# Routing operations set between the pieces of the last block steps, and one coded payload per tile, half of it made on GpSimd

## The edit

It sets the routing operations of a step between the pieces of the block's work of that step, on all four engines, where before they stood behind them in one lump. It makes one payload per tile, a number whose exponent tells the tile and whose fraction tells the row, in place of two: ScalarE makes it for the first two tiles of a chunk and GpSimd for the other two, and the table's matmuls have 128 columns in place of 256. The matmuls of the second half of a chunk come one step after those of the first. The side rows (weights and mask) get a buffer for each chunk in place of a ring of four, the mask is written there as bf16 by VectorE, GpSimd subtracts the maximum, and ScalarE's exponential runs once per chunk. A gathered row is 225 numbers in place of 257. The table, the positions and the counts move to other PSUM banks.

```diff
-SIDE = 2 * E + 1
+SIDE = E + E // 2 + 1
...
-        d_fwd, d_back, d_lg, d_tab, d_pos, d_fold = ps[0], ps[1], ps[2], (ps[3], ps[5]), ps[4], ps[2]
-        d_cnt = ps[4][:, TPC * E:TPC * E + E]
+        d_fwd, d_back, d_lg, d_tab, d_fold = ps[0], ps[1], ps[2], ps[3], ps[2]
+        d_pos, d_cnt = ps[2][:, TPC * E:2 * TPC * E], ps[2][:, 0:E]
         b_tr, b_gu, b_y, b_gate, b_up = ps[0:2], (ps[2], ps[4]), (ps[3], ps[5]), ps[6], ps[7]
         of = lambda s, lag, n: s - lag if 0 <= s - lag < n else None
-        ROUTE = NC + 5
+        ROUTE = NC + 4
...
-                sp.wait_ge(maskf_done, c + 1)
+                sp.wait_ge(mask_done, c + 1)
                 sp.wait_ge(e8_done, c + 1)
                 sp.wait_ge(rden_done, c + 1)
-                sp.dma_start(rows(c, slice(D, D + SIDE)), side[:, c % 4, :, :]).then_inc(side_out[c % 4], 16)
+                sp.dma_start(rows(c, slice(D, D + SIDE)), side[:, c, :, :]).then_inc(side_out, 16)
...
                             pe.wait_ge(hg_done, n * NF + j - 1)
                         pe.matmul(b_h[j % 2][:], k.wf1[:, g % 2, j * P:(j + 1) * P], k.xt[:, at(c)], start=True, stop=True).then_inc(hp_done, 1)
 
-            def c_step(s):
+            def tab_half(c, first):
+                if c == 0:
+                    pe.wait_ge(g2_done, N)
+                pe.wait_ge(hi_hot, c + 1)
+                for j in (first, first + 1):
+                    t = c * TPC + j
+                    if j < 2:
+                        pe.wait_ge(pay_p, 2 * c + j + 1)
+                    else:
+                        pe.wait_ge(pay_t, 2 * c + j - 1)
+                    for g in range(NG):
+                        mm = pe.matmul(d_tab[:, g * P:(g + 1) * P], hot_hi[:, c % 3, j, g * P:(g + 1) * P], pay[:, c % 2, j, g * P:(g + 1) * P],
+                                       start=(t == 0 and g == 0), stop=(t == NT - 1), skip_group_check=True)
+                    mm.then_inc(tab_done, 1)
+
...
+                if (c := of(r, 3, NC + 1)) is not None and c >= 1:
+                    tab_half(c - 1, 2)
+                if (c := of(r, 0, NC)) is not None:
+                    pe.wait_ge(y_done, c + 1)
+                    if c >= 1:
+                        pe.wait_ge(xn_done, c)
+                    else:
+                        pe.wait_ge(qf_done, N)
+                    for j in range(TPC):
+                        mm = pe.transpose(d_fwd[:, j * D:(j + 1) * D], y[:, c % 2, j * D:(j + 1) * D], k.ident[:])
...
+                if (c := of(r, 2, NC)) is not None:
+                    m = mask[:, c, :, :]
+                    pe.wait_ge(const_done, 8)
+                    pe.wait_ge(mask_done, c + 1)
+                    pe.wait_ge(lgc_done, c + 1)
+                    if c >= 1:
+                        pe.wait_ge(cntb_done, c)
+                    for i in range(TPC):
+                        q = TPC - i
+                        mm = pe.matmul(d_pos[:, i * E:TPC * E].rearrange("p (j e) -> p j e", e=E) if i else d_pos, k.ones[:] if i else far_tri[:],
+                                       m[:, i - 1:i, :].to_broadcast([P, q, E]) if i else m, start=i == 0, stop=(c == 0 and i == TPC - 1),
+                                       skip_group_check=True)
...
+                if (c := of(r, 1, NC)) is not None:
+                    pe.wait_ge(zt_done, c + 1)
+                    if c >= 1:
+                        pe.wait_ge(lgc_done, c)
+                        pe.wait_ge(pos8_done, c)
+                        pe.wait_ge(cntb_done, c)
+                    else:
...
-            def d_step(s):
-                if s < NC:
-                    fwd(s)
...
-                if (c := of(s, 2, NC)) is not None:
-                    m = mask[:, c % 2, :, :]
-                    pe.wait_ge(const_done, 6)
...
-                    pe.matmul(d_pos[:, 0:TPC * E], far_tri[:], m.rearrange("p j e -> p (j e)"), start=True, stop=False, skip_group_check=True)
...
-                if (c := of(s, 4, NC)) is not None:
-                    if c == 0:
-                        pe.wait_ge(g2_done, N)
-                    pe.wait_ge(hi_hot, c + 1)
-                    for j in range(TPC):
-                        t = c * TPC + j
-                        pe.wait_ge(pay_p, t + 1)
-                        pe.wait_ge(pay_t, t + 1)
-                        for g in range(NG):
-                            mm = pe.matmul(d_tab[g // 2][:, (g % 2) * 2 * P:(g % 2 + 1) * 2 * P], hot_hi[:, c % 3, j, g * P:(g + 1) * P],
-                                           pay[:, c % 2, j, g, :, :].rearrange("p l w -> p (l w)"),
-                                           start=(t == 0 and g % 2 == 0), stop=(t == NT - 1), skip_group_check=True)
-                        mm.then_inc(tab_done, 1)
...
-            for s in range(FROM + ROUTE):
-                if s < STEPS:
-                    c_step(s)
-                if s >= FROM:
-                    d_step(s - FROM)
+                if (c := of(r, 3, NC)) is not None:
+                    tab_half(c, 0)
 
...
-            pe.wait_ge(diag_done, 2)
+            pe.wait_ge(diag_done, 1)
...
+            def pay_half(c, first):
+                for j in (first, first + 1):
+                    t = c * TPC + j
+                    if j == 0:
...
+                    act.activation(pay[:, c % 2, j, :], hot_lo[:, c % 2, j, :], ACT.Copy, scale=scale[:, t:t + 1]).then_inc(pay_p, 1)
+
+            for s in range(FROM + ROUTE):
+                r = s - FROM
...
+                if (c := of(r, 1, NC)) is not None:
+                    act.wait_ge(back_done, c + 1)
...
+                if (c := of(r, 2, NC)) is not None:
+                    act.wait_ge(pos_done, c + 1)
...
+                if (c := of(r, 3, NC)) is not None:
+                    pay_half(c, 0)
                 if i := item(s, A_W2):
                     n, g, c = i
...
+                if (c := of(r, 1, NC)) is not None:
+                    act.wait_ge(lg_done, c + 1)
...
+                if (c := of(r, 0, NC)) is not None:
+                    act.wait_ge(nmr_done, c + 1)
...
-            def pay_rows(c, j0):
-                for j in (j0, j0 + 1):
-                    t = c * TPC + j
...
-                    act.activation(pay[:, c % 2, j, :, 0, :], hot_lo[:, c % 2, j, :].rearrange("p (g w) -> p g w", w=P), ACT.Copy,
-                                   scale=pplus[:]).then_inc(pay_p, 1)
...
-                if (c := of(s, 3, NC)) is not None:
-                    pay_rows(c, 2)
...
-                for c in (range(QUIET - 1) if s == QUIET else (s - 2,) if QUIET < s < NC + 2 else ()):
-                    act.wait_ge(nm1_done, c + 1)
-                    act.wait_ge(lgc_done, c + 1)
-                    if c >= 4:
-                        act.wait_ge(side_out[c % 4], 16 * (c // 4))
-                    for j in range(TPC):
-                        act.activation(side[:, c % 4, j, 0:E], lg[:, c % 4, j, :], ACT.Exp, bias=nm1[:, c % 4, j:j + 1])
+                for c in (range(QUIET - 1) if r == QUIET else (r - 2,) if QUIET < r < NC + 2 else ()):
+                    act.wait_ge(sub_done, c + 1)
+                    act.activation(side[:, c, :, 0:E], side[:, c, :, 0:E], ACT.Exp)
                     act.wait_ge(d8_done, c + 1)
-                    if c >= 4:
-                        act.wait_ge(den_done, c - 3)
-                    act.activation(e8[:, c % 4, :, :], d8[:, c % 4, :, :], ACT.Exp).then_inc(e8_done, 1)
-
...
+                    act.activation(e8[:, c, :, :], d8[:, c, :, :], ACT.Exp).then_inc(e8_done, 1)
...
-                dve.tensor_scalar(pplus[:], k.iota_pf[:], 1.0, None, ALU.add).then_inc(const_done, 1)
+                dve.tensor_scalar(pplus[:], k.iota_pf[:], float(TILE), None, ALU.add).then_inc(const_done, 1)
+                dve.tensor_scalar(two_i[:], eid_i[:], float(2 ** 22), float(127 * 2 ** 23), ALU.mult, ALU.add).then_inc(const_done, 1)
+                dve.wait_ge(const_done, 7)
+                dve.tensor_scalar(scale[:], two_i[:].bitcast(F32), pplus[:], None, ALU.mult).then_inc(const_done, 1)
...
-            def d_step(s):
-                if (c := of(s, 0, NC)) is not None:
+            for s in range(FROM + ROUTE):
+                r = s - FROM
...
-                if (c := of(s, 2, NC)) is not None:
+                if i := item(s, A_N1):
+                    n, g, c = i
+                    norm_apply(dve, k, L1, n, c)
...
+                if (c := of(r, 2, NC)) is not None:
                     dve.wait_ge(pos8_done, c + 1)
...
-                    dve.wait_ge(const_done, 6)
+                    dve.wait_ge(const_done, 8)
                     if c >= 2:
-                        dve.wait_ge(pay_p, (c - 1) * TPC)
-                        dve.wait_ge(pay_t, (c - 1) * TPC)
-                    shape = [P, TPC * NG, 8, HALF]
+                        dve.wait_ge(pay_p, 2 * (c - 1))
+                        dve.wait_ge(pay_t, 2 * (c - 1))
...
-                if (c := of(s, 1, NC)) is not None:
```

(172 more changed lines are left out.)

258 lines of the change are left out of this document (62 added, 196 removed).

## The computation

```python
# layer 3, the last of it: eight blocks on x (8 x 512 tokens x 128)
x = _layernorm(x + _L1_attn_ref(x, ...))
# layer 4: 64 experts, top 8 of them, capacity 64 tokens each
logits = x @ router_w.T
probs = softmax(logits)
topk_w, topk_ids = top_k(probs, 8)
topk_w = topk_w / sum(topk_w)
onehot = flat_e[:, None] == arange(64)[None, :]
pos = cumsum(onehot, axis=0)[arange(N), flat_e] - 1
valid = pos < 64
idx = where(valid, flat_e * 64 + pos, 64 * 64)
x_buf = zeros(64 * 64 + 1, 128).at[idx].set(x[tok])
g, u = einsum('ecd,edf->ecf', xb, w_gate), einsum('ecd,edf->ecf', xb, w_up)
y = einsum('ecf,efd->ecd', silu(g) * u, w_down)
routed = segment_sum(y[safe] * (flat_w * valid), tok)
x = _layernorm(x + routed + shared(x))
```

## The kernel as it stood

| | |
|---|---|
| median of 3 runs | 1313.57 us (1305.59 to 1313.74) |
| the profiled execution | 1313.29 us |
| its span | 1311.6 us |
| busy, share of the span | TensorE 91%, VectorE 76%, ScalarE 65%, GpSimd 54% |
| granted TensorE clock, mean | 0.951 of full speed |
| chain that ended last, by engine | TensorE 66%, VectorE 4%, GpSimd 3%, ScalarE 2% |

### Profiler output for the unedited kernel

The page is one execution under the profiler, slowest core; times in us unless marked ns, Lnnn a source line. Parts: engine busy times, 40 slices in busy tenths (PEclk is TensorE's granted clock), DMA queues, the critical chain, the costliest instruction groups (busy, mean ns, idle before and its releaser), DMA issues.

```text
span 1311.6 us, 19416 instructions
## 1 busy us (share of the span) xinstructions
PE 1199.7 (91%) x5225; PEld 725.7 (55%) x5225; DVE 999.3 (76%) x3352; ACT 846.2 (65%) x1382; POOL 702.6 (54%) x864
## 2 busy tenths in 40 slices
PE   6999979859999999999999999999999985579867
PEld 5898854424545554545545545545545444448866
DVE  6999945647888888888888888888888757756436
ACT  2444432257877887887887887887887854745335
POOL 4878731234455455455455455455455545657775
PEclk9999989979999999999999999999999996789669
DMA  2000000040002002002002002002000020336553
GB/s 90 2 1 1 2 25 1 0 153 0 1 1 89 1 1 89 1 1 88 1 0 89 1 1 89 1 1 94 1 1 1 1 81 0 66 93 196 164 177 89
DMA packets 41884, 55.60 MB, mean 42 GB/s; under 512 B 9477, under 2 KB 31463, under 8 KB 41776
## 3 DMA queue, kind: packets, MB, share of 16 engines
q1 hardware_dynamic: 34608, 42.01, 10.2%
q0 software_dynamic: 7168, 12.34, 3.3%
HBM read 39.90 MB, written 25.18 MB: 50 GB/s over the span
## 4 chain that ended last, share of the span: by engine, by line
PE 66%; DVE 4%; POOL 3%; ACT 2%; issue 2%; DMA 2%; POOLq 0%; ACTq 0%; DVEq 0%; SPq 0%
PE bank L752 16%; PE bank L778 16%; PE bank L426 5%; PE bank L462 4%; PE bank L795 4%; PE bank L766 4%; PE bank L768 4%; PE bank L770 4%; PE bank L927 1%; PE bank L947 1%; PE bank L935 1%; DMA xt<-contrib,sum_row 1%; PE bank L884 1%; DVE c_third L453 1%; PE bank L892 1%
## 5 line engine op out<-in xcount | busy, mean ns | idle before, releaser
L752 PE MATMUL bank<-xt,wf 128*128 128x512 f32 x512 | 242.5, 596 | 0.1
L958 ACT ACTIVATE c_second<-bank,wf 128x512 f32<-128x512 f32 x256 | 175.7, 687 | 102.7 <-PE bank L752 89.2
L778 PE MATMUL bank<-c_second,wf 128*128 128x512 f32 x512 | 230.3, 592 | 0.0
L453 DVE TENSOR_SCALAR c_third<-bank,c_ln_mv,c_ln_rstd 128x128 f32<-128x128 f32 x512 | 174.7, 404 | 21.0 <-POOL c_ln_rstd L446 20.6
L433 DVE BATCH_NORM_STATS2 c_ln_st<-bank 128x6 f32<-128x128 f32 x512 | 114.0, 285 | 70.1 <-PE bank L426 70.1
L778 PEld LDWEIGHTS bank<-c_second,wf 128*128 128x128 f32 x512 | 97.0, 190 | 120.5 <-issue 120.5
L752 PEld LDWEIGHTS bank<-xt,wf 128*128 128x128 f32 x512 | 92.6, 191 | 93.7 <-issue 92.1
L446 POOL TENSOR_TENSOR c_ln_rstd<-c_ln_var,mhalf 128x4 f32<-128x4 f32 x128 | 132.4, 1034 | 10.0
L1394 POOL TENSOR_TENSOR c_first<-c_first 128x512 f32<-128x512 f32 x64 | 81.1, 1267 | 101.9 <-ACT c_first L979 101.9
L1399 POOL TENSOR_TENSOR c_third<-c_third,xt 128x512 f32<-128x512 f32 x64 | 81.0, 1265 | 75.4 <-ACT c_third L986 75.4
L1407 POOL TENSOR_TENSOR c_third<-c_third,xt 128x512 f32<-128x512 f32 x64 | 81.4, 1271 | 64.9 <-ACT c_third L994 64.9
(11 more groups left out here) (222 smaller groups left out, 2570.0 us busy)
## 6 DMA issues: line engine op xcount, KB each, us to landing
contrib<-zeros SPq DMA_DIRECT2D x32, 512.0 KB, 5.0
c_first<-in_wgu SPq DMA_DIRECT2D x32, 192.0 KB
c_first<-in_wd SPq DMA_DIRECT2D x32, 96.0 KB
wf<-in_w SPq DMA_DIRECT2D x8, 258.0 KB, 3.0
rows<-c_side SPq DMA_DIRECT2D x8, 258.0 KB, 4.3
wf<-in_w SPq DMA_DIRECT2D x8, 256.5 KB, 3.0
xt<-in_xt SPq DMA_DIRECT2D x8, 256.0 KB, 5.2
rows<-base SPq DMA_DIRECT2D x8, 256.0 KB, 4.8
```

The lines of the kernel that those rows point to most:

```text
L453: ts = dve.tensor_scalar(L.xn[:, c % L.ring, j, :], L.fwd[:, j * D:(j + 1) * D], L.mv[:, j, 0:1], L.rstd[:, c % 2, j:j + 1], ALU.subtract, ...
L752: pe.matmul(b_h[j % 2][:], k.wf1[:, g % 2, j * P:(j + 1) * P], k.xt[:, at(c)], start=True, stop=True).then_inc(hp_done, 1)
L778: mm = pe.matmul(b_g[:], k.wf2[:, g % 2, j * D:(j + 1) * D], h[:, c % 2, j, :], start=j == 0, stop=j == NF - 1)
L958: act.activation(h[:, c % 2, j, :], b_h[j % 2][:], ACT.Gelu_apprx_tanh, bias=k.wf1[:, g % 2, FF + j:FF + j + 1]).then_inc(hg_done, 1)
```

## On the chip

New time over old: 0.9846, so faster.

The kernel after took 1290.28 us in the median (1289.25 to 1294.17), the kernel before 1313.46 us beside it. The ratio is 0.9846, with a 95% interval of 0.9815 to 0.9876: faster by 16 to 24 us. The two medians lie 23.2 us apart, more than the middle of that interval; one of the four runs of before took 1305.59 us.

A forecast was written before the change was run, and what follows sets the result against it. VectorE, not TensorE, was taken as busiest where drain meets routing, with part of its 37 us waiting winnable. 1313.6 - 4 (payload, exponential) - 4 (ring) - 8 (interleaving) - 1.5 (end) gave 1296 us, between 1284 and 1309.

The forecast's parts named there:

- What bounds the passage: Where block drain meets routing: VectorE busiest, 82.75 us of 120, losing almost no work; part of its 37 us waiting winnable.
- Interleaving: In the five drain steps, routing operations no longer stand in one lump behind block work; 8 us of waiting taken back.
- Halved payload and single exponential: In the routing, ScalarE sheds about 15 us and GpSimd 12, mostly beside VectorE; counted as 4 us gained.
- The ring of side buffers: In the routing, GpSimd's 8.0 us wait for an earlier chunk's store, with VectorE waiting up to 3.3 us; 4 us gained.
- The end: Half the last chunk's table matmuls move a step earlier and one diagonal product falls away; about 1.5 us gained.
- An expert loop that "stays as it is": The expert loop behind the routing was expected to stay as it is.
- The way to the slower side: Routing between norm pieces holds in-order queues; five drain steps grow 4 us each, ending at 1324 us; slower by over 1%: 0.08.

## Review

### Why the forecast was right, and where its terms were off

The forecast was 1296 us, a gain of 17.5 us as the sum of four terms, with a range of 1284 to 1309 us. The kernel took 1290.28 us, 0.9846 of before, a gain of about 20 us. **The main cause is the interleaving of the routing with the pieces of the block steps.** With it alone undone, so that each step's routing stands in one lump behind its block work, the kernel took 1307.02 us, and the passage from the last full block step to the token list, with which the gathers for the experts can start, took 119.5 us in place of 105.9. The second cause is the single payload: with two payloads again the kernel took 1303.64 us and the passage 112.8 us. With both undone it took 1313.67 us, 1.0016 of before, and the passage 124.8 us, as before.

That the sum came so near is in part luck. The 4 us counted for the side buffers did not come, and interleaving brought 4 to 6 us more than was counted; the two errors nearly cancel. In the two traces 5.3 us of the gain lie outside the passage, where the forecast expected nothing.

- *What bounds the passage.* The forecast said that TensorE does not, that VectorE loses almost no work, and that only part of VectorE's waiting can be won, 37 us of 120. In the main that held: of the 18.9 us that the passage lost, 13.2 were VectorE's idle time. But VectorE's work fell too, from 85.3 to 79.6 us; 2.8 us of that are one-hot tables (`hot_lo`) that took 9.8 us in place of 12.6. And TensorE was nearly as busy as VectorE, 84.0 us of the passage before against 85.3, which the forecast's rows show as well (83.12 us of the 120 against 82.75); in the drain after it is the busiest engine, 45.18 us of 59.11.
- *Interleaving, counted as 8 us.* Right in its kind, too small. In the passage it was worth 12.0 us with two payloads and 13.6 us with one. The forecast looked for it in the five drain steps and held it low because "the norm chains still pass through VectorE and GpSimd in turn". In a lump the routing's norm chain and the block's norm chain stood one behind the other, 7.1 us of one step in which TensorE was idle for 3.2 us; the mixing set them beside each other. VectorE's idle time in the drain fell from 25.0 to 15.1 us. Only 5.1 of the 13.6 us show in the drain; the other 8.5 us are routing that was done in the drain and is missing behind it.
- *Halved payload and single exponential, counted as 4 us.* Of the right size in the passage: the payload was worth 5.3 us in a lump and 6.9 us when interleaved. ScalarE shed 14.8 us in the passage, as forecast, GpSimd 7.4 in place of 12, since one of its payloads took 1013 ns in place of 736. In the measured time the payload was worth 6.7 and 13.4 us (by the ratios to before 7.6 and 11.9). What the time has beyond the passage lies, in one traced execution of each kernel, 4.4 us behind the token list and 2.8 us ahead of the passage; why is not shown.
- *The ring of side buffers, counted as 4 us.* This step failed. Six buffers in the kernel before took away GpSimd's 8.0 us wait for the store, and the time was 0.9991 of before (0.9976 to 1.0005), a gain of 3.1 us at most and perhaps none. With interleaving and payload undone, and the buffers kept, nothing was left of the gain. GpSimd's wait was long, but VectorE behind it waited at most 3.3 us at a time; that most of this was off the path is inferred from the time.
- *The end, counted as 1.5 us.* No run has it alone. In the traces the stretch from the start of the last one-hot table to the token list fell from 7.87 to 6.26 us, which fits.
- *An expert loop that "stays as it is".* The loop's work stayed, its time did not: 145.8 us from the token list to the end before, 142.5 us after. In the first 20 us of it the granted TensorE clock was 0.83 before and 0.91 after, and the first scatter left 17.0 and 15.4 us after the list; from there the loop goes in steps of 2.6 us on GpSimd's queue, so that a late start is kept. That is 1.6 of the 3.3 us; where the other 1.7 come from stays open.
- *The way to the slower side,* that routing between the norm pieces would make each drain step 4 us longer, did not come about: the drain fell from 65.6 to 59.1 us. It is what an earlier lump does: with the routing in a lump and begun one step earlier, the drain grew to 74.0 us.
- *What fell after the result.* It looked as if the gain came from a head start, as the routing's first transposes stood 9 us earlier in the passage. The lump begun one step earlier had that start and more, and took 1308.41 us.

In the measured times the two causes together are worth 6.7 us more than the sum of each alone (23.4 against 10.0 and 6.7). By the ratios to the kernel before beside each it is 4.3 us, and the interval of the kernel after alone is 8 us wide, so this surplus is not clear of noise. In the traces about 1.6 us of it are in the passage and 2.7 us behind the token list; the rest lies ahead of the passage, where the work is the same in all kernels.

### What to carry to other kernels

When a stage's head overlaps another stage's tail, set its operations between the other's pieces so that two chains of small dependent operations run beside each other and beside a long matmul; here starting the stage earlier as a lump only lengthened the steps that it was put into (9.8 us for 8.6 us saved). A long wait on an engine that is not the fullest is no gain until a run without it says so. Judge an engine's place on the chain of waits by moving the work: the payloads on GpSimd stood on it, and moving them to ScalarE gained nothing (99.9 us in place of 99.6 up to the last one-hot table, and 2.1 us lost behind it).

### What the runs showed of the hardware

TensorE's granted clock between the drain and the token list went with the payload, not with the order: the four kernels with two payloads had 0.76, 0.79, 0.81 and 0.82 there, the four with one 0.55, 0.58, 0.60 and 0.61, near the lower of its two levels, 1.2 GHz. In the block steps, where it was busy 29.94 us of 30, it had 1.00. The gain came in spite of the lower clock; why the two groups differ is not shown. The Trainium skill, page "TensorE: Matmul & The Clock Gate", section "Part 1: The HAM clock gate", states that the throttled state is the default and that activity releases it. The rows agree in so far as the clock was 1.00 in the block steps and lower behind the drain, where TensorE was busy 40.01 us of 59.28 before and 32.35 us of 46.78 after.

In the first 20 us behind the token list the first scatter left the later, the lower the granted clock was: 15.4 us after the list at 0.91, 17.0 at 0.83, 17.9 to 18.4 at 0.74 (three kernels) and 19.2 to 19.3 at 0.66 (three kernels). That the clock sets it is not shown apart. The rows are of after, of before, and of the kernel with all payloads on ScalarE; the clock is the third number from the end:

```profile
1144.83:1164.83 20.00, 15.61 (x96) 10.49 (x97) 10.12 (x53) 5.41 (x17) 12.53 (x13) 0.91 0.35 94
```

```profile
1165.78:1185.78 20.00, 15.81 (x84) 10.49 (x85) 8.93 (x48) 4.77 (x14) 11.21 (x12) 0.83 0.33 91
```

```profile
1149.09:1169.09 20.00, 15.71 (x68) 10.21 (x69) 8.00 (x39) 3.37 (x10) 9.48 (x10) 0.66 0.23 64
```

GpSimd's payloads slowed where they met VectorE's one-hot tables. They come in pairs, eight after: the four that met a table took 2.21 to 3.36 us, the four that were free of one, or nearly, 1.35 to 1.55 us. The first pair below stood between two tables; the second began with one (after, timeline: start us, us):

```profile
1077.95 1.37 POOL L1385 TENSOR_SCALAR c_pay<-c_hot_lo,c_scale 128x512 bf16<-128x512 bf16 x2
...
1104.63 1.22 DVE L1209 TENSOR_TENSOR c_hot_hi<-c_hi_of,c_fl 128x2048 bf16<-128x2048 bf16 x1
1104.75 2.33 POOL L1385 TENSOR_SCALAR c_pay<-c_hot_lo,c_scale 128x512 bf16<-128x512 bf16 x2
```

The pair took 2.33 us in place of 1.37, 0.96 us longer. The Trainium skill, page "SBUF — State Buffer", section "SBUF: two separate sides", states that GpSimd and a VectorE operation with two SBUF inputs lock a shared port pair against each other for the whole instruction; the trace agrees with that, as the table has two inputs in SBUF and the pair got longer by most of its 1.22 us.
